# Later loads in wider rows, a flag task of its own, and an output product in three float32r parts in an 8-core attention and feed-forward kernel

## The diff under test

- The inputs, the projection weights and the residual are laid out on the host so that each partition's rows of one transfer are side by side (2 KB instead of two pieces of 1 KB). The integer weights are loaded in twelve pieces of 384 columns instead of fourteen.
- The three small loads (projection biases, value bias, flag) are one. The copy of the flag is a task of its own on POOL; it stood inside the scaling of the first LN1.
- The residual (one load per half), the output weight and its bias are loaded behind the last part of half 0 (`late`), not behind the inputs.
- LN1 of half 1 is normalised on DVE, not ACT, and has no product of mean and scale any more.
- The output product was eight float32 matmuls per half (two row blocks, two depth blocks, with the stationary `wo_sb` and `wv`); it becomes high times high, high times low and low times high in float32r. ACT writes the high part of `wv`, DVE the low part (`wvt_low`); the weight is split once (`wo_hi`, `wo_lo`).
- ln4 of half 1 subtracts the mean first, beside the scale's computation, and multiplies and adds the residual in one instruction. The residual was shifted by ln2's bias in that last instruction; ACT now does this ahead (`x1_mean`).
- The urgencies, and so the orders of all engines, are new.

```diff
 def shifted(k, X):
-    return (k == "ln1") == (X == 1) or k == "ln2"
+    return X == 0 and k != "ln1" or k == "ln2"
...
+    add(("flag",), "gpsimd", 300, ("small",), ("ln1_scale", 0, 1))
...
-    add(("x1_load", 0), "sync", 500, ("ones",), wire=2000)
-    add(("x1_load", 1), "sync", 1700, ("x1_load", 0), wire=900)
+    for n, wire in enumerate((100, 800, 800, 800)):
+        add(("late", n), "sync", 560, ("KQ_p2", 0, 1, 1), ("late", n - 1) if n else None, wire=wire)
...
-            add(("wvt_out", X, k), "scalar", 285, ("wvt", X, k), ("attn", was) if X else None, ("x1_load", 1))
-        add(("attn", X), "tensor", 2200, *[("wvt_out", X, k) for k in range(DT)], ("bo_lo",))
+            add(("wvt_out", X, k), "scalar", 360, ("wvt", X, k), ("attn", was) if X else None, ("small",))
+            add(("wvt_low", X, k), "vector", 370, ("wvt_out", X, k))
+        add(("attn", X), "tensor", 1650, *[("wvt_low", X, k) for k in range(DT)], ("bo_lo",), ("wo_lo",))
...
-                    rows = x_keys[X * KEYS + n * 2 * P:X * KEYS + (n + 1) * 2 * P]
-                    sp.dma_start(x_in[:, X, 2 * n:2 * n + 2], rows.rearrange("(t p) d -> p t d", p=P)).then_inc(x_loaded[X][n], 16)
+                    sp.dma_start(x_in[:, X, 2 * n:2 * n + 2].rearrange("p t d -> p (t d)"), x_keys[(X * 2 + n) * P:(X * 2 + n + 1) * P])\
+                      .then_inc(x_loaded[X][n], 16)
...
-                    if (k, X, i) == ("ln1", 0, [1]):
-
-                        pool.wait_ge(small_loaded, 16 * 2)
-                        nc.gpsimd.tensor_copy(sums[:, 0], valid[:].broadcast_to([P, H])).then_inc(v_filled, 1)
+                elif kind == "flag":
+                    pool.wait_ge(small_loaded, 16)
+                    nc.gpsimd.tensor_copy(sums[:, 0], valid.broadcast_to([P, H])).then_inc(flag_copied, 1)
...
+                elif kind == "wvt_low":
+
+                    X, k = a
+                    dve.wait_ge(wv_high, X * DT + k + 1)
+                    nc.vector.scalar_tensor_tensor(wv_b[:, k], banks("wvt", X, k)[0][:, 0:ROWS_Q], bv_sb[:, k:k + 1], wv_a[:, k].bitcast(F32),
+                                                   ALU.add, ALU.subtract).then_inc(read_last["vector"], 1)
...
-                    dve.wait_ge(rstd_done["ln4", X, t], 1)
-                    ln_norm("ln4", X, t, attn[:, X, t], banks("down0", X)[t][:, 0:D]).then_inc(y_norm[X], 1)
+                    dve.wait_ge(*moments_of("ln4", X, t))
+                    nc.vector.tensor_scalar(attn[:, X, t], banks("down0", X)[t][:, 0:D], mean_rstd("ln4", X, t)[0], None, ALU.subtract)\
+                      .then_inc(y_norm[X], 1)
...
-                elif kind == "ln1_norm":
-                    X, i = a
-                    act.wait_ge(scales_done["ln1", X, i], 1)
-                    for t in range(2 * i, 2 * i + 2):
-                        nc.scalar.activation(x_in[:, X, t], x_in[:, X, t], ACT.Identity, **ln_scalars("ln1", X, t)).then_inc(xh_done[X], 1)
...
+                    pe.wait_ge(wo_low, 1)
+                    for k in range(DT):
+                        pe.wait_ge(wv_high, X * DT + k + 1)
+                        for t in range(QT):
+                            for w in (wo_a, wo_b):
+                                nc.tensor.matmul(bank[t][:, 0:D], wv_a[:, k, t * P:(t + 1) * P], w[:, k], start=False, stop=False)
                     for t in range(QT):
                         for k in range(DT):
                             pe.wait_ge(*freed("wvt", X, k))
-                            ins = nc.tensor.matmul(bank[t][:, 0:D], wv[:, k, t * P:(t + 1) * P], wo_sb[:, k], start=False, stop=k == DT - 1)
+                            ins = nc.tensor.matmul(bank[t][:, 0:D], wv_b[:, k, t * P:(t + 1) * P], wo_a[:, k], start=False, stop=k == DT - 1)
```

More of the change, by code:

```diff
@@ L119 @@
 HELPER = ("gpsimd", "vector")
-W_PIECES = [(n, k, c, c + width) for n, blocks, columns, width in ((0, DT, HID, HID // 2), (1, DT, HID, HID // 2), (2, HT, D, D))
-            for k in range(blocks) for c in range(0, columns, width)]
+W_PIECES = [(n, c, c + HID // 2) for n in range(3) for c in range(0, DT * HID, HID // 2)]
 W_LOADED = [16 * sum(piece[0] == n for piece in W_PIECES) for n in range(3)]
@@ L182, in tasks @@
                        (("x_load", 1, 0), 800), (("x_load", 1, 1), 720)):
-        add(name, "sync", 500 if name != ("small",) else 1000, last, wire=wire)
+        add(name, "sync", 500, last, wire=wire)
         last = name
     add(("ones",), "sync", 980, last, wire=350)
+    add(("flag",), "gpsimd", 300, ("small",), ("ln1_scale", 0, 1))
     for n in range(3):
@@ L191, in tasks @@
             k = (X, i)
[L192 to L197, removed]
+            add(("ln1_stat", *k), "vector", 1050, ("x_load", X, i), ("ln1_stat", X, 0) if i else None)
+            add(("ln1_scale", *k), "gpsimd", 660, ("ln1_stat", *k), ("ln1_scale", X, 0) if i else None)
+            add(("ln1_norm", *k), "vector", 660, ("ln1_scale", *k), ("ln1_norm", X, 0) if i else None)
         for i in range(2):
@@ L228, in tasks @@
         add(("V_out", X), "scalar", 1150, ("V", X))
-    add(("bo_hi",), "scalar", 500, ("x1_load", 1))
+    add(("bo_hi",), "scalar", 500, ("late", 0))
     add(("bo_lo",), "gpsimd", 500, ("bo_hi",))
+    add(("wo_hi",), "scalar", 560, ("late", 1))
+    add(("wo_lo",), "gpsimd", 1180, ("wo_hi",))
     for k in MAX_LIST:
@@ L264, in tasks @@
             ("mask", X, g, q) if q in ("A", "B") else ("exp", *last_unit(X, g, q)),
-            ("pv_out", *GROUP_LIST[gn - 1]) if first and gn else None, ("pv", *PV_LIST[n - 1]) if n else None, ("V_out", X))
+            ("pv_out", *GROUP_LIST[gn - 1]) if first and gn else None, ("pv", *PV_LIST[n - 1]) if n else ("flag",), ("V_out", X))
     for n, (X, g) in enumerate(GROUP_LIST):
@@ L296, in tasks @@
                 add((k + "_scale", X, i), "gpsimd", 515 + 275 * shifted(k, X), (k + "_stat", X, i))
[L297 to L300, removed]
+                if last and k == "ln4":
+                    add(("ln4_norm", X, i), "vector", 320, ("ln4_stat", X, i))
+                    add(("ln4_add", X, i), "vector", 430, ("ln4_norm", X, i), ("ln4_scale", X, i), ("x1_mean", X, i))
+                elif last:
+                    add((k + "_norm", X, i), "vector", 510 if k == "ln2" else 480 if k != "ln3" else 325, (k + "_scale", X, i), ("late", 3))
+                    if k == "ln3":
+                        add(("x1_mean", X, i), "scalar", 330, ("ln3_norm", X, i), ("ln2_scale", X, i))
                 else:
@@ L303, in tasks @@
                     if k != "ln3":
-                        add((k + "_add", X, i), "gpsimd", 715, (k + "_norm", X, i), ("x1_load", 0))
+                        add((k + "_add", X, i), "gpsimd", 715, (k + "_norm", X, i), ("late", 2))
             if k != "ln3":
@@ L328, in tasks @@
             t[same[n]][2].append(same[n - 1])
+    for kind in ("ln2_norm", "ln3_norm", "ln4_norm", "ln2_add", "ln4_add", "x1_mean"):
+        for X in range(HALVES):
+            if (kind, X, 1) in t:
+                t[kind, X, 1][2].append((kind, X, 0))
     return t
@@ L365, in plan @@
         length(k)
-        way[k] += URGENCY.get(k[:3], URGENCY.get(k[:2], URGENCY.get(k[0], 0)))
+        way[k] += URGENCY.get(k, 0)
     orders = {e: [] for e in ("sync", "gpsimd", "vector", "scalar", "tensor", "wire")}
@@ L414 @@
 HOP = {("tensor", "scalar"): 200, ("tensor", "vector"): 200, ("vector", "tensor"): 240, ("scalar", "tensor"): 220}
-LANDING = {"x_load": 1900, "wp_load": 1900, "small": 1900, "ones": 1300, "x1_load": 1800, "w_load": 1800, "stack": 1250, "shift": 950, "store": 1350}
-EARLY = {("T_lo", "KQ"): 800, ("KQ", "KQ_p0"): (740, 0), ("w_split", "KQ"): 400, (("w_high", 1), "KQ"): 1200, (("w_split", 1), "KQ"): 1500,
+LANDING = {"x_load": 1900, "wp_load": 1900, "small": 1900, "ones": 1300, "late": 1800, "w_load": 1800, "stack": 1250, "shift": 950, "store": 1350}
+EARLY = {("T_lo", "KQ"): 800, ("KQ", "KQ_p0"): (740, 0), ("w_split", "KQ"): 400, (("w_high", 1), "KQ"): 1200, (("w_split", 1), "KQ"): 1500, ("wvt_low", "attn"): 400,
          ("own_hi", "KQ"): 1200, ("own_lo", "KQ"): 1700, ("xt_lo", "gu"): 800,
@@ L423 @@
 URGENCY = {
[L424 to L427, removed]
@@ L450 @@
-    87, ("split", 0, 2): 16532, ("turn", 0, 2): 40578, ("turn_out", 0, 2): -14289, ("turn", 0, 3): 3373, ("turn_out", 0, 3): -3826,
-    ("shift", 0, 3): 354, ("turn", 0, 4): -24, ("split", 1, 0): 58174, ("turn", 1, 0): -352, ("shift", 1, 0): -106, ("turn", 1, 1):
-    -712, ("shift", 1, 1): 99, ("split", 1, 2): 90276, ("turn", 1, 2): 93802, ("turn_out", 1, 2): 14034, ("shift", 1, 2): 16849,
-    ("split", 1, 3): 136, ("turn", 1, 3): 78385, ("turn_out", 1, 3): 12632, ("split", 1, 4): 283, ("turn", 1, 4): -233, ("shift", 1,
@@ L454 @@
-    4): -1280, ("split", 1, 5): -21696, ("turn", 1, 5): 800, ("split", 1, 6): -2538, ("turn_out", 1, 6): -220, ("shift", 1, 6):
-    -1376, ("split", 1, 7): -18455, ("turn", 1, 7): 25773, ("turn_out", 1, 7): 610, ("shift", 1, 7): 47848, ("split", 1, 8): 6274,
```

(109 more changed lines are left out.)

60 lines of the change are left out of this document (17 added, 43 removed), and 37 rows, old and new, of the table URGENCY.

## The program it belongs to

```python
# x: (4, 1024, 256) float32, 16 heads of 16, hidden 768
def attn(y):
    q = einsum('bsd,hde->bhse', y, W_q) + b_q        # k and v alike
    scores = q @ k^T / sqrt(16), causal mask
    wv = softmax(scores) @ v                          # -> (b, s, 256)
    return wv @ W_o.T + b_o

def ffn(y):                                           # integer weights * 1/127
    return (silu(y @ wg.T) * (y @ wu.T)) @ wd.T

x = x + layernorm(attn(layernorm(x)))
x = x + layernorm(ffn(layernorm(x)))
```

## The kernel as it stood

| | before |
|---|---|
| time, median of 3 runs | 132.16 us (131.98 to 133.15) |
| span of the profiled execution, slowest core (core 4) | 131.9 us |
| spans of the eight cores | 127.3 to 131.9 us |
| busy: PE / DVE / ACT / POOL | 86% / 68% / 63% / 48% |
| DMA packets; under 2 KB | 11,647; 11,438 |
| HBM read | 4.99 MB |

### One profiled run, no edit

One profiled execution on the slowest core, in us unless ns is written; L12 is line 12 of the kernel. 1 busy time (PEld: TensorE's weight loads), 2 busy tenths in 40 slices (PEclk: granted clock), 3 DMA queues, 4 the chain that ended last, 5 costly groups with the idle time before them and its releaser, 6 DMA issues.

```text
span 131.9 us, 3222 instructions; the slowest of 8 cores (127.3 to 131.9 us)
## 1 busy us (share of the span) xinstructions
PE 112.9 (86%) x1020; PEld 77.3 (59%) x1020; DVE 89.4 (68%) x253; ACT 82.9 (63%) x170; POOL 63.4 (48%) x169
## 2 busy tenths in 40 slices
PE   1995993099998999899999999999999799899930
PEld 0253892076594644565554656456664589899920
DVE  1796753065757999999999798680155439837873
ACT  3082798006779999995884796659968603737500
POOL 8415699415897851633262060171097124660660
PEclk9999599559999999999999999999999859999995
DMA  3859999963564875310000000000000000000022
GB/s 80 230 135 284 132 218 218 230 180 88 154 170 101 257 231 155 96 46 3 0 6 1 5 1 1 0 6 1 7 0 0 0 5 5 0 5 0 0 80 80
DMA packets 11647, 10.59 MB, mean 80 GB/s; under 512 B 1871, under 2 KB 11438, under 8 KB 11630
## 3 DMA queue, kind: packets, MB, share of 16 engines
q1 hardware_dynamic: 11246, 9.59, 29.9%
q0 software_dynamic: 384, 0.79, 2.5%
HBM read 4.99 MB, written 0.52 MB: 42 GB/s over the span
## 4 chain that ended last, share of the span: by engine, by line
PE 55%; DVE 8%; POOL 5%; issue 4%; DMA 1%; ACT 0%; DVEq 0%
PE psum L1370 13%; PE psum L1349 12%; PE psum L1262 11%; PE psum L1329 10%; PE psum L1396 4%; DVE junk L976 3%; DVE attn L920 2%; DMA q_stack<-max_t 1%; PE psum L1378 1%; PE psum L1336 1%; PE psum L1384 1%; POOL rest_k L833 1%; POOL part_k L849 1%; PE psum L1403 1%; DVE attn L1074 1%
## 5 line engine op out<-in xcount | busy, mean ns | idle before, releaser
L976 DVE CUSTOM_DVE_ANT_0 junk<-psum,mask 128x256 bf16<-128x256 f32 (+1 forms) x64 | 49.5, 818 | 11.2 <-PE psum L1329 10.3
L1140 ACT ACTIVATE probs<-psum 128x512 f32<-128x512 f32 x64 | 34.9, 613 | 9.4 <-PE psum L1349 8.2
L1329 PE MATMUL psum<-k_stack,q_stack 96*128 96x512 bf16 (+1 forms) x96 | 25.6, 355 | 7.1 <-DMA k_stack<-part_k 5.6
L1349 PE MATMUL psum<-q_stack,k_stack 99*128 99x256 bf16 (+3 forms) x192 | 22.8, 246 | 0.5 <-DMA q_stack<-max_t 0.3
L1349 PEld LDWEIGHTS psum<-q_stack,k_stack 99*128 99x128 bf16 x192 | 15.3, 97 | 8.8 <-issue 1.0
L877 POOL TENSOR_SCALAR_AFFINE_SELECT probs<-probs 128x256 f32<-128x256 f32 x24 | 9.2, 416 | 16.9 <-ACT probs L1140 14.5
L1370 PE MATMUL psum<-probs,v_all 128*32 128x256 f32 (+2 forms) x320 | 17.2, 341 | 0.0
L815 POOL TENSOR_TENSOR rstd<-moments,neg_half 128x1 f32<-128x1 f32 (+1 forms) x16 | 9.6, 599 | 15.3 <-DVE moments L912 15.3
L1329 PEld LDWEIGHTS psum<-k_stack,q_stack 96*128 96x128 bf16 x96 | 7.1, 98 | 14.1 <-issue 7.0
L1370 PEld LDWEIGHTS psum<-probs,v_all 128*32 128x32 f32 x320 | 8.9, 109 | 6.4 <-issue 2.1
L861 POOL CAST max_part<-row_max 128x4 bf16<-128x4 f32 (+2 forms) x14 | 2.6, 189 | 18.0 <-DVE row_max L976 18.0
(11 more groups left out here) (140 smaller groups left out, 218.9 us busy)
## 6 DMA issues: line engine op xcount, KB each, us to landing
k_stack<-part_k SPq DMA_DIRECT2D x24, 128.0 KB, 3.8
x_in<-in_x_keys SPq DMA_DIRECT2D x4, 256.0 KB, 5.7
q_stack<-part_q POOLq DMA_DIRECT2D x12, 64.0 KB, 4.4
w_int<-in_wg SPq DMA_DIRECT2D x4, 192.0 KB, 4.7
q_stack<-part_q SPq DMA_DIRECT2D x12, 64.0 KB, 2.0
w_int<-in_wu SPq DMA_DIRECT2D x4, 192.0 KB, 2.5
w_int<-in_wd SPq DMA_DIRECT2D x6, 128.0 KB, 3.0
x<-in_x_own SPq DMA_DIRECT2D x1, 512.0 KB, 12.8
```

The source lines that it names most:

```text
L976: nc.vector.tensor_tensor_reduce(out=junk[:, at % 2, 0:n], in0=scores, in1=mask[:, S - n:], scale=1.0, scalar=MASKED, op0=ALU.add, op1=ALU ...
L1140: nc.scalar.activation(prob_unit(X, g, q, hh)[:, 0:columns(X, q)], banks("st", *a)[0][:, 0:columns(X, q)], ACT.Exp, scale=HD ** -0.5)\
L1329: ins = nc.tensor.matmul(bank[half][:, 0:width], q_stack[0:TERM_ROWS, X, h, t * P:(t + 1) * P], k_stack[0:TERM_ROWS, half, h, 0:width], st ...
L1349: ins = nc.tensor.matmul(to[:, at:at + n], k_stack[0:SCORE_ROWS, j // KT, g * GROUP + h, (j % KT) * P:(j % KT + 1) * P], q_stack[0:SCORE_R ...
```

## Forecast, written ahead of the run

The prediction took the first 26 us to be bound by transfers. From 132.2 us it took 3.5 (start), 1.0 (output product) and 0.5 (last LN), added 0.5 back: 127.7, stated as 127.5 us, range 124.7 to 130.2.

## Timing with the edit

The edit saved 3.8% of the run time.

| | before | after |
|---|---|---|
| time, median (lowest to highest) | 132.43 us (131.98 to 133.15) | 127.48 us (126.47 to 127.89) |
| ratio after / before, 95% interval | | 0.9616 [0.9552, 0.968] |
| spans of the eight cores | 127.3 to 131.9 us | 123.1 to 125.5 us |
| DMA packets; under 2 KB | 11,647; 11,438 | 9,807; 8,318 |

The kernel is 3.8% faster. To see where, each core's span is cut at two matmuls: the first score product (max0) and the last matmul of half 1's output product, by their start times in each core's trace.

The account below looks back on a forecast made before the run.

Parts of the forecast that it names:

- The start: First score product, first 26 us: first maxima near 22.5 us instead of 26.4 us, 4 us earlier, 3.5 us kept.
- The output product: Half 1, final chain, 3.59 us: twelve float32r products take 1.5 to 2.6 us by clock; 1 us kept.
- the bytes: Load queues ahead of the stacks: moving residual and output weight back takes out 0.77 MB, about 3.2 us at 242 GB/s.
- the shift would last to the end: From 40 us on TensorE is nearly full, so the earlier start should last; 3.5 of 4 us kept.
- the counter-case: New orders put half 1's LN1 and late loads ahead of needed work, ending at 133.5 us; slower by over 1%: 0.04.
- 0.5 us back: Loss allowed for LN1 moved from ACT to DVE, four low parts, and late loads competing with half 1's stacks.
- the flag wait: POOL stands 4.0 us on the flag load ahead of the own_a copies; a separate task gains up to 1.5 us.
- The last LN: Final layer norm: hiding one rstd of 0.56 us behind a subtraction gains 0.5 us.

## Review

### Why the forecast of 127.5 us held, and which of its terms did not

The forecast was 127.5 us and 127.48 us was measured. The direction, the stage and the main mechanism, loads that stood in the queues ahead of the stacks, were right. That the number was met to 0.02 us is luck. The start and what was kept of it were put 1 us too low: 3.5 us were kept, and 4.45 us came (4.63 us at the start, less 0.18 us in the middle). The output product was put 0.9 us too high: 1 us, and 0.14 us at full clock. The two cancel, and the forecast's last 0.2 us, from a sum of 127.7 to 127.5 us, had no reason given.

**The main cause: 0.77 MB of loads stood in the queues ahead of transfers on the path.** The residual and the output weight, needed only near 90 us, were issued right behind the inputs, so that the transfers that build the key and query stacks came behind them and TensorE stood 5.2 to 6.3 us at its first score product (2.1 to 3.2 us after the change). In the old kernel, with only these loads moved behind the last stack transfers, to 54 to 59 us in the slowest core, the time was 129.52 us, 0.9791 of before [0.9717, 0.9866]. In the new kernel, with only these loads put back, it was 131.66 us, 4.2 us more than 127.48 us. The forecast had the first score product 4 us earlier; it was 4.63 us in the mean of the cores (24.75 to 20.12 us), and 4.2 us of that came with the loads alone (20.55 us). The forecast made its 4 us of two terms, 3.2 us for the bytes and up to 1.5 us for the flag, and here too one was too small and the other fell. The bytes were priced at 242 GB/s, a rate of the slowest core from 24 to 28 us. With the loads put back in the new kernel one core moved 194 to 214 GB/s from 12 to 24 us; at that rate 0.77 MB are 3.6 to 4.0 us, an estimate.

It was the transfers that grew longer, not their issuing. With the loads put back, POOL issued the last parts of the query stack at 16.84 us in one core and TensorE started at 23.85 us; without them the same core issued at 17.07 us and started at 19.66 us. The loads came from SyncE and the delayed parts from POOL. The Trainium skill ("DMA: Bandwidth & Descriptors", section "Issuing engines are not separate DMA queues") says that DMAs of all issuing engines run on the same 16 DMA engines and interleave. This trace agrees: 7.0 us from POOL's issue to the product with SyncE's loads ahead, 2.6 us without.

**That the shift would last to the end** was forecast with half a microsecond's discount. It lasted: 80.58 us from the first score product to the last output product before, 80.76 us after. It does not last by itself, though. With the same loads issued at 40 us in the old kernel, the score products started as early (20.65 us), but a 6 KB transfer of row maxima went out behind them, TensorE waited 2.2 to 5.8 us for it in every core, worked at 1.2 GHz for ten microseconds in the slowest, and the time was 135.68 us. There the issuing counted as well: in the slowest core the maxima lay ready for 2.65 us while SyncE issued the loads. This is half of the counter-case that the forecast had named (late loads ahead of work that half 1 needs), in another kernel. In the new one the loads lie apart (in its slowest core the output weight at 38.0 us, the residual in two pieces at 50.4 and 52.3 us), and TensorE waited 1.2 us at most at a time for the row maxima between 40 and 75 us. For the late loads, half 1's LN1 on DVE and the added low parts the forecast gave 0.5 us back; the middle is 0.18 us longer.

**That the flag wait was worth part of it** fell. The forecast gave up to 1.5 us to POOL's wait for the flag load, since POOL makes the query copies behind it, and TensorE did wait 0.4 to 1.5 us for these copies over the eight cores. With the flag copied behind the query copies in the old kernel that wait vanished, the wait for the stack transfers grew from 5.2 to 6.3 us before to 6.1 to 7.3 us, and the time was 132.94 us, 1.0028 of before [0.9984, 1.0071]. The forecast had allowed for part of it being under the same wait; all of it was. With the loads out of the way the flag was not tried alone. The flag task, the wider rows and the new orders together moved the start by 0.43 us then (20.55 to 20.12 us).

**That the output product would give 1 us** was mis-sized. The forecast took its 3.59 us from the slowest core, where the clock had just fallen, and set against it a range that began at full clock. At full clock eight float32 products took 1.65 us up to the next stage's matmul and the twelve float32r products 1.51 us. With the float32 products back in the new kernel the time was 127.41 us (median of three), 0.9585 of before [0.9493, 0.9677], not to be told from 0.9616. At the lower clock it was 3.10 us against 2.49 us, so that even there the gain was 0.6 us; and of the eight profiled cores before only the slowest had that clock there.

**The last LN**, whose subtraction now runs beside the scale's computation, was put at 0.5 us and gave 0.41 us (3.52 to 3.11 us from the first statistic to the last addition). The stretch from the last output product to the end became 0.71 us shorter; the other 0.3 us were not traced.

**The rows of 2 KB** were given nothing in the sum, and gave nothing: with the inputs and projection weights in 1 KB rows the new kernel took 127.09 us, 0.96 of before [0.9546, 0.9654]. The Trainium skill ("Perfetto Trace Analysis", section "DMA Optimizations") says that DMAs under 2 KB have a significant overhead per transfer and that larger ones can raise throughput a lot. These runs show no time from the step from 1 KB to 2 KB: once the loads were out of the way, the queues' share was 0.40 to 0.49 from 8 to 12 us and 0.47 to 0.79 from 12 to 16 us over the cores. That the queues had room, and the rows were for that reason worth nothing, is likely but was not tried.

**What stays open.** The loads alone give 2.1% in the old kernel, all else without them 0.7%, and together they give 3.8%. The missing 1% is no larger than the intervals of the three ratios together. In the profiled executions it lies in the middle: there the moved loads alone cost 0.67 us (80.58 to 81.25 us), all else alone 0.41 us (80.99 us), and both together only 0.18 us (80.76 us). But the late copy of the flag, which changed nothing in the time, moved the middle by 0.36 us as well, so that this may be chance. That the new orders, made with the late loads in the plan, save something there was only argued. LN1 of half 1 on DVE and the new orders were not tried alone.

### What to carry to other kernels

Look at what the queues carry in the microseconds ahead of the first long wait on a transfer, and for each load ask when it is first needed: here three quarters of a megabyte needed near the end cost 3 to 4 us at the start. When you move it, keep it from going out in one block just ahead of a small transfer on the path, and check that in the trace: the same loads, moved, cost 3 us in one place and gained 3 us in another, 13 us later. A load on the same issuing engine delays what comes behind it twice, by its issuing and by its bytes. Take the price of a product from several cores, since the slowest one's clock may have halved there.

### What the runs showed of the hardware

- A wait of TensorE on a transfer can cost more than its length. With all loads issued at 40 us in the old kernel, the granted clock in the slowest core was 0.50 from 50 to 60 us behind a 3.6 us wait at 46 to 50 us, with TensorE busy for 5.00 of 5.00 us in each of the two stretches. Another core had a wait of 3.7 us there and a clock of 0.66 from 50 to 55 us and 1.00 from 55 us on, and one with 2.2 us kept 1.00. Before, behind the idle stretch from 20 to 24 us, it was 0.50 from 24 to 28 us.
- Loads that SyncE issued delayed transfers that POOL issued later: with 0.77 MB of loads put back behind the inputs of the new kernel, it took 5.9 to 8.2 us over the eight cores from POOL's issue of the last parts of the query stack to the first score product, which needs them, and 2.6 to 3.1 us without these loads.
- Eight float32 matmuls of 128x256 held TensorE for 1.65 us at full clock, about 0.21 us each, and twelve float32r ones, which start every 0.12 us, for 1.51 us; at the lower clock it was 3.10 and 2.49 us. Three float32r products in place of a float32 one were therefore no gain worth naming at full clock, and the float32 form had its first row block ready 0.3 us sooner.
